# First norm transposed by the DMA engines, first tile's keys and values moved, third norm's transposes moved, two sets of up integers

### What is the reference?

```python
def layer(x, ctx_768, ...):            # x: (64, 256, 256), ctx_768: (64, 77, 192), fp32
    x = x + attn(layernorm(x))         # linear attention: relu(q), relu(k), 16 heads of 16,
                                       #   out = q (k^T v) / (q . sum k), then @ Wout + bout
    x = x + xattn(layernorm(x), ctx)   # softmax attention over 77 context rows, then @ Wo
    x = x + ffn(layernorm(x))
    return x

def ffn(x):                            # 768 hidden, weights 4 bit in blocks of 32, activations 16 bit
    x = act_qdq(x)                     # act_qdq: scale by the largest |value| of the whole tensor, round
    up = act_qdq(x @ lpbq_dequant(w_up).T)
    gate = act_qdq(x @ lpbq_dequant(w_gate).T)
    sig = fixed_qdq_u16(sigmoid(gate))
    gate = act_qdq(gate * sig)
    o = act_qdq(gate * up)
    return o @ lpbq_dequant(w_down).T
```

### Which lines change?

The first norm of every element but the first is halved in its own layout (high half on ScalarE, low half on VectorE, both fp16), and each half is transposed by a DMA transpose from one buffer in SBUF to another, issued by SyncE behind the load of a later element; the transposed halves have a new layout with the tile outermost. Keys and values of tile 0 come ahead of the denominators, where the transposes of the first and third norm stood; those of tile 1 come later. The third norm's transposes come right behind the second's and go to another PSUM bank. VectorE's order is changed to suit. In the feed-forward part the up integers have two sets of buffers, and the gate levels of the last two chunks that GpSimd made are made by VectorE.

```diff
@@ SyncE
+            def first_norm_ready(b):
+                sp.wait_ge(p_q, b)
+                sp.wait_ge(a_xn[0], b + 1)
+                sp.wait_ge(v_xl[0], b + 1)
+
+            def transpose_first_norm():
+                for half, s in enumerate((d_x1h, d_x1l)):
+                    sp.dma_start_transpose(xn1T[half][:].rearrange("p t k c -> p (t k) c"), xn1h[half][:]).then_inc(s, 16)
...
                 if there(b + 3) and not only(b, -2):
                     load_ctx(b + 3, 1 - par)
+                    first_norm_ready(b + 2)
                     load_x(b + 3, 1 - par)
+                elif there(b + 2) and not only(b, -2):
+                    first_norm_ready(b + 2)
+                if there(b + 2) and not only(b, -2):
+                    transpose_first_norm()
                 if there(b - 1):
                     store_xn(b - 1, 1 - par)
@@ VectorE
+            def low_first_norm(b):
+                dve.wait_ge(a_xn[0], b + 1)
+                ge(dve, d_x1l, 16 * (b - 1))
+                vec.scalar_tensor_tensor(out=xn1h[1][:], in0=xn1[:].rearrange("p t d -> p (t d)"), scalar=NUP, in1=xn1h[0][:],
+                                         op0=ALU.mult, op1=ALU.subtract).then_inc(v_xl[0], 1)
...
                 if s:
                     masked_keys(b + 1)
                     linear_attention(b + 1)
+                if there(b + 2) and not only(b, -2):
+                    low_first_norm(b + 2)
...
                 if s:
+                    first_residual(b + 1, 1 - par)
+                    aggregate(1, b + 1)
+                if there(b - 1):
                     normalise(2, b - 1, x2[1 - par], xn3)
...
-                if there(b + 2) and not only(b, -2):
-                    dve.wait_ge(a_xn[0], b + 3)
-                    low(3, xn1T, NUP, v_xl[0])
@@ ScalarE
+            def high_first_norm(b):
+                act.wait_ge(v_xn[0], b + 1)
+                ge(act, d_x1h, 16 * (b - 1))
+                sc.activation(xn1h[0][:], xn1[:].rearrange("p t d -> p (t d)"), ACT.Copy, scale=NUP).then_inc(a_xn[0], 1)
...
-                if there(b + 2) and not only(b, -2):
-                    copy_xn(0, b + 2, 3, xn1T[0], NUP)
@@ TensorE
-                if there(b + 2) and not only(b, -2):
-                    pe.wait_ge(v_xn[0], b + 3)
...
-                    transpose_tiles(3, xn1, p_xn[0])
-                if there(b - 1):
-                    pe.wait_ge(v_xn[2], b)
-                    pe.wait_ge(v_oTl, upto(b + 2))
...
-                    transpose_tiles(0, xn3, p_xn[2])
+                if there(b + 2):
+                    if not only(b, -2):
+                        pe.wait_ge(d_x1h, 16 * (b + 2))
+                    ge(pe, v_oTl, b + 2)
+                    if only(b, -2):
+                        keys_and_values(0, v_xl[0], 1)
+                    else:
+                        keys_and_values(0, d_x1l, 16 * (b + 2))
                 if t_:
                     denominators(b, par)
                     weighted_values(b, par)
-                if there(b + 2):
-                    pe.wait_ge(v_xl[0], b + 3)
-                    ge(pe, v_x1, b + 2)
-                    keys_and_values(1)
                 if s:
                     pe.wait_ge(v_xn[1], b + 2)
                     transpose_tiles(3, xn2, p_xn[1])
+                if there(b - 1):
+                    pe.wait_ge(v_xn[2], b)
...
+                    transpose_tiles(2, xn3, p_xn[2])
                 if only(b, NB - 1):
                     transpose_weights(0)
                 if there(b + 2):
-                    ge(pe, v_oTl, b + 2)
-                    ge(pe, a_xn[2], b)
-                    keys_and_values(0)
+                    ge(pe, v_x1, b + 2)
+                    keys_and_values(1, None, None)
@@ feed-forward: GpSimd, VectorE, ScalarE
-            two_by_two(gp, NCH, pool_levels)
+            two_by_two(gp, NCH - 2, pool_levels)
...
+            late_levels(NCH - 2, 2, 0)
+            gate_level(NCH - 2, 2, 0, NCH // 2 - 1)
             sigmoid_levels(NCH - 1, 0, 1)
-            gate_level(NCH - 2, 2, 0, NCH // 2 - 1)
-            for j in range(NP):
-                gate_level(NCH - 1, j, 1, NCH // 2 - 1)
+            late_levels(NCH - 1, 1, 1)
+            gate_level(NCH - 1, 0, 1, NCH // 2 - 1)
+            late_levels(NCH - 1, 2, 1)
+            gate_level(NCH - 1, 1, 1, NCH // 2 - 1)
+            gate_level(NCH - 1, 2, 1, NCH // 2 - 1)
...
-                vec.tensor_tensor(gs[j][:].rearrange("p a c -> p (a c)"), zl[j], uq[j][:], ALU.mult).then_inc(v_p, 1)
+                vec.tensor_tensor(gs[j][:].rearrange("p a c -> p (a c)"), zl[j], gate_integers(j, par), ALU.mult).then_inc(v_p, 1)
...
+            def up_levels(n, par, use):
+                for j in range(NP):
+                    act.wait_ge(p_f, 2 * NU + n * NP + j + 1)
+                    if isinstance(n, int):
+                        act.wait_ge(v_z, (NCH - 2 + n) * NP + j + 1)
+                    else:
+                        act.wait_ge(v_p, (n - 2) * NP + j + 1)
+                    nc.scalar.activation(gate_integers(j, par).rearrange("p (a c) -> p a c", a=2), pair(j), ACT.Copy,
+                                         scale=sc[:, KU:KU + 1]).then_inc(a_f, 1)
```

More of the change, by code:

```diff
@@ L158, in attention_phase @@
         xn3 = sb("xn3", [P, NT, D], F32)
-        xn1T = [sb(f"xn1T{i}", [P, KC, N], F16) for i in range(2)]
+        xn1T = [sb(f"xn1T{i}", [P, NT, KC, P], F16) for i in range(2)]
+        xn1h = [sb(f"xn1h{i}", [P, NT * D], F16) for i in range(2)]
         xn2T = [sb(f"xn2T{i}", [P, KC, N], F16) for i in range(2)]
@@ L231, in attention_phase @@
         v_xl = [sem(f"v_xl{i}") for i in range(2)]
+        d_x1h, d_x1l = sem("d_x1h"), sem("d_x1l")
         v_oTl, v_o2Tl = sem("v_oTl"), sem("v_o2Tl")
@@ L379, in exact_keys @@
             def exact_keys(b, par):
-                if there(b - 2):
-                    gp.wait_ge(v_xn[2], b - 1)
+                ge(gp, v_x2, b - 1)
                 pool.tensor_tensor(kl[:], kTm[:], kh[:], ALU.subtract).then_inc(g_k, 1)
@@ L460, in body @@
                     ones_columns(b + 1, 1 - par)
+                    exact_keys(b + 1, 1 - par)
                 if there(b - 1):
@@ L463, in body @@
                 if there(b + 1):
-                    exact_keys(b + 1, 1 - par)
                     ln_scale(1, b + 1)
@@ L505, in normalise @@
                 dve.wait_ge(g_rs[i], b + 1)
-                ge(dve, p_xn[i], b)
+                ge(dve, p_xn[i] if i else a_xn[i], b)
                 for t in range(NT):
@@ L585, in low @@
             def low(bank, parts, scale, s):
-                vec.scalar_tensor_tensor(out=parts[1][:].rearrange("p k n -> p (k n)"), in0=ps[:, bank, :], scalar=scale,
-                                         in1=parts[0][:].rearrange("p k n -> p (k n)"), op0=ALU.mult,
+                hi, lo = (t[:].rearrange("p k n -> p (k n)" if len(t.shape) == 3 else "p t k c -> p (t k c)") for t in parts)
+                vec.scalar_tensor_tensor(out=lo, in0=ps[:, bank, :], scalar=scale, in1=hi, op0=ALU.mult,
                                          op1=ALU.subtract).then_inc(s, 1)
+            def low_first_norm(b):
[3 more added lines that the diff above has]
+                                         op0=ALU.mult, op1=ALU.subtract).then_inc(v_xl[0], 1)
             def at_batch(ap, b):
@@ L699, in body @@
                     spread_levels(0)
-                if there(b - 1):
-                    dve.wait_ge(v_x2, b)
-                    stats(2, b - 1, x2[1 - par])
-                    aggregate(2, b - 1)
                 if only(b, NB):
@@ L707, in body @@
                     small_values(b + 1, 1 - par)
+                if there(b - 1):
+                    dve.wait_ge(v_x2, b)
+                    stats(2, b - 1, x2[1 - par])
+                if s:
                     dve.wait_ge(a_oT, b + 2)
                     low(0, oT, VUP, v_oTl)
+                if there(b - 1):
+                    aggregate(2, b - 1)
                 if only(b, NB - 1):
@@ L722, in body @@
                 if s:
-                    first_residual(b + 1, 1 - par)
-                    aggregate(1, b + 1)
-                if there(b + 2) and not only(b, -2):
-                    dve.wait_ge(a_xn[0], b + 3)
-                    low(3, xn1T, NUP, v_xl[0])
-                if s:
                     normalise(1, b + 1, x1[1 - par], xn2)
@@ L731, in body @@
                     block_scales(2)
+                if there(b - 1):
+                    dve.wait_ge(v_xn[2], b)
+                    vec.tensor_reduce(at_batch(xmax, b - 1), xn3[:], AX.XY, ALU.max, apply_absolute_value=True)
                 if t_:
@@ L734, in body @@
                     cross_attention(b)
+                if s:
+                    dve.wait_ge(a_xn[1], b + 2)
+                    low(3, xn2T, NUP, v_xl[1])
                 if only(b, NB - 1):
@@ L739, in body @@
                     stats(0, b + 3, xin[1 - par])
[L740 to L745, removed]
```

(85 more changed lines are left out.)

### What does the profiler show before the change?

The page is one execution under the profiler, slowest core; times in us unless marked ns, Lnnn a source line. Parts: engine busy times, 40 slices in busy tenths (PEclk is TensorE's granted clock), DMA queues, the critical chain, the costliest instruction groups (busy, mean ns, idle before and its releaser), DMA issues. The chain is left out here.

```text
span 2383.8 us, 62984 instructions
## 1 busy us (share of the span) xinstructions
PE 2318.0 (97%) x21818; PEld 1502.4 (63%) x21818; DVE 2031.8 (85%) x3647; ACT 1283.4 (54%) x2063; POOL 870.3 (37%) x1371
## 2 busy tenths in 40 slices
PE   7999999999999999999998799999999899989999
PEld 5677777777777777777776344444444344458888
DVE  7888888888888888888888788889999999986665
ACT  4555555555555555555554477768888544443332
POOL 4444444444444444444444122226777400000000
PEclk9999999999999999999999799999999999999999
DMA  3111111111111111111110377767989898899996
GB/s 104 44 43 43 43 43 43 43 40 40 43 43 43 43 43 43 43 42 40 42 43 28 115 264 270 267 255 241 295 293 295 279 327 305 303 334 333 331 339 242
DMA packets 165054, 361.50 MB, mean 152 GB/s; under 512 B 17420, under 2 KB 57932, under 8 KB 165017
## 3 DMA queue, kind: packets, MB, share of 16 engines
q1 hardware_dynamic: 141128, 293.11, 36.8%
q10 hardware_dynamic: 23888, 67.91, 7.1%
HBM read 184.79 MB, written 176.16 MB: 151 GB/s over the span
## 5 line engine op out<-in xcount | busy, mean ns | idle before, releaser
L1802 PE MATMUL ps<-R,wh 128*128 (+1 forms) x2304 | 693.2, 380 | 6.3 <-DVE R L1496 4.2
L1802 PE MATMUL ps<-R,wl 128*128 (+1 forms) x1152 | 438.1, 380 | 0.0
L1802 PEld LDWEIGHTS ps<-R,wh 128*128 128x128 f16 x2304 | 225.9, 98 | 291.7 <-issue 16.3
L1877 PE MATMUL ps<-wh,R 128*128 128x256 f16 x1536 | 254.0, 274 | 3.7 <-DVE R L1657 3.7
L1877 PE MATMUL ps<-wl,R 128*128 128x256 f16 x768 | 210.5, 274 | 0.0
L597 DVE TENSOR_REDUCE mtile<-ps 128x16 bf16<-128x1280 f32 x128 | 190.9, 1491 | 11.6 <-PE ps L939 11.4
L1802 PEld LDWEIGHTS ps<-R,wl 128*128 128x128 f16 x1152 | 113.0, 98 | 131.3 <-issue 1.4
L358 POOL TENSOR_TENSOR ve<-mv,epst 128x2 f32<-128x2 f32 x192 | 38.3, 199 | 430.3 <-DVE mv L501 430.3
L1749 ACT ACTIVATE uq<-ps,sc 128x1024 int16<-128x1024 f32 x96 | 106.8, 1113 | 140.3 <-PE ps L1802 127.0
L1764 ACT ACTIVATE R<-R 128x1024 f16<-128x1024 int16 x96 | 94.4, 1046 | 155.7 <-PE ps L1877 146.2
L1877 PEld LDWEIGHTS ps<-wh,R 128*128 128x128 f16 x1536 | 151.1, 98 | 22.1 <-DVE R L1657 3.7
(11 more groups left out here) (238 smaller groups left out, 5461.5 us busy)
## 6 DMA issues: line engine op xcount, KB each, us to landing
gate_scratch<-gs ACTq DMA_DIRECT2D x96, 512.0 KB, 3.1
product_scratch<-gs SPq DMA_DIRECT2D x96, 512.0 KB, 4.4
R<-product_scratch SPq DMA_DIRECT2D x96, 512.0 KB, 6.3
gf<-gate_scratch SPq DMA_DIRECT2D x48, 512.0 KB, 4.9
gs<-gate_scratch SPq DMA_DIRECT2D x48, 512.0 KB, 4.8
level_scratch<-gz SPq DMA_DIRECT2D x96, 256.0 KB, 3.6
xf<-level_scratch SPq DMA_DIRECT2D x96, 256.0 KB, 3.6
xin<-in_x SPq DMA_DIRECT2D x64, 256.0 KB, 2.6
```

What stands on the lines that cost most here:

```text
L1802: last = te.matmul(o, lhs[:, w, col:col + P], tokens(n, k, part), start=(k == 0 and q == 0), stop=(k == KC - 1 and q == 2))
L1877: last = te.matmul(o, lhs[par][:, c0:c0 + P], rhs[:, 2, w0:w0 + D], start=(k == 0 and q == 0), stop=(k == FT - 1 and q == 2))
```

### How long did it take before?

| | us |
|---|---|
| kernel before, median of 3 | 2387.54 (2386.15 to 2387.65) |
| profiled execution, its own time / its span | 2385.47 / 2383.8 |
| busy in the span: TensorE, VectorE, ScalarE, GpSimd | 2318.0, 2031.8, 1283.4, 870.3 |
| attention, stretch 100 to 1290 us: TensorE, VectorE, ScalarE, GpSimd busy | 1187.0, 1023.6, 607.8, 543.9 of 1190 |
| the same stretch: granted TensorE clock, DMA share | 1.00, 0.13 |
| product stage, stretch 1900 to 2150 us: TensorE, VectorE busy, DMA share | 240.7, 225.3 of 250, 0.91 |

### What was expected?

The prediction took TensorE to bound the attention stage, and summed 2387.5 - 30 (transposes) + 12 (transfer waits) - 5 (feed-forward gap) = 2364.5 us. It forecast 2365 us, range 2346 to 2412 us.

### What happened to the run time?

The kernel now needs 2.0% more time.

| | us |
|---|---|
| kernel before, median | 2386.87 (2386.15 to 2387.65) |
| kernel changed, median | 2435.32 (2429.00 to 2437.32) |
| ratio | 1.0198, 95% interval 1.0179 to 1.0218 |
| span of the profiled execution, before / changed | 2383.8 / 2427.2 |

The change makes the kernel 2% slower, some 48 us. The two profiled spans differ by 43.4 us. Nearly all of it is in the attention stage: TensorE's transpose of the row maxima of the softmax comes at 1357.1 us for the last element instead of 1315.8 us, though for the first element it comes at almost the same time (43.5 and 43.8 us), so 63 elements cost 41.6 us more, 0.66 us each.

A forecast was written before the change was run, and what follows sets the result against it.

The forecast's parts named there:

- The step on the landing: Attention stage: transposed first-norm halves land at about 734 to 735 us; TensorE waits 0.2 us per element, some 12 us.
- The strongest counter-case that the prediction named: Attention stage: transfers queue fully behind the load, land 1.2 us late every element; about 2427 us; chance of slower 0.32.
- The step on TensorE staying full: Attention stage: four transposes off TensorE save about 0.48 us per element, about 30 us for 63, if it stays full.
- The step on the feed-forward part: Feed-forward: ScalarE's 3.69 us idle before the first up integers, with TensorE's product stage after it, nearly closes; about 5 us.

### Why the kernel became slower, and where the prediction went wrong

**Main cause.** TensorE waits about 0.9 us per element for the transposed halves of the first norm, some 57 us for 63 elements, and the transposes taken off it were worth 0.48 us, some 30 us. Both transfers are issued only when VectorE has finished the low half, behind a load of 256 KB. In one element of its trace the high half was issued 0.72 us after the low half was ready and reached TensorE 2.83 us after that, 0.7 us too late; the low half, issued 1.25 us later still because a transposing transfer holds the issuing queue that long, cost only 0.06 us more. With the same transposing transfers, but the high half issued as soon as it exists and ahead of the 256 KB load, the kernel took 2381.6 us instead of 2435.3 us, 0.3% below the kernel before. With plain transfers in their place, which leaves the transposition out of the computation, and the load behind them it took 2379.9 us. Both keep the new order of TensorE's and VectorE's work. So the wait for the transfers is what made the change a loss; this is shown, not argued.

**Not the kind of transfer alone, nor the load alone.** Plain transfers behind the load landed 2.7 us after issue, transposing ones with the load behind them 2.5 us, and each step alone left the kernel at 2418 to 2419 us. Only plain transfers without the load ahead landed after 2.1 us. Either cause is enough to keep a half late, so taking one away shows only part of the price of both. The Trainium skill (DMA: Bandwidth & Descriptors, Rules for kernel authors) says to issue a transfer early and to wait for it late, so that the fixed cost overlaps with compute. The runs agree: issuing the high half 3 us earlier, ahead of the 256 KB load, so that the low half no longer stood behind it, was worth 54 us.

**The step on the landing failed by its size.** The prediction saw 2.7 us between the low half being ready and TensorE wanting the first keys and values, took the transfers to run like plain ones and to overlap the 256 KB load, and set the wait at 0.2 us per element, 12 us in all; its own landing times, 734 to 735 us where 734.0 us was wanted, allowed up to 1 us. It measured about 0.9 us, some 57 us. The slack was sized well: 2.84 us in the changed kernel (733.10 to 735.94). But the high half took 3.55 us from the low half being ready to TensorE starting on it. The load did not hide it: even plain transfers behind the load landed only 2.7 us after issue, against 2.1 us without it. And no row had a price for the transposing transfers, so they were charged like plain ones: 2.5 us to land without the load, and 2.51 us of issue for two instead of 1.13 us. The strongest counter-case that the prediction named, transfers too late for every element and 2427 us, had the right mechanism and should have been the main case. Its nearness to the measured 2435.3 us is partly luck: it had transfers 1.2 us late where 0.9 us was measured, none of the 0.26 us per element of other losses below, and a gain of 5 us in the feed-forward part that did not come.

**The step on TensorE staying full failed too.** Four transposes were rightly worth 0.48 us, but "30 us if TensorE stays full" supposed that nothing else in an element would grow. With no transfer waited for (plain transfers, the load behind them), an element became only 0.19 us shorter, 12 us in 63. About 0.1 us went ahead of the denominators, where the last pair of keys and values takes 0.52 us to the next start instead of 0.43 us. Another 0.16 to 0.18 us went to the second norm's queries, which wait 0.24 to 0.26 us for a low half where they waited 0.08 us: keys and values in the place of the transposes take 1.30 us where those took 0.97 us, so denominators, their reciprocal and VectorE's work behind it come later. With keys and values moved behind the weighted values, so that TensorE waited for no transfer, the denominators came before the exponentials and lost 0.42 us: the kernel took 2387.4 us, the same as before. In the two runs that kept the new order without waiting for transfers the whole change was worth 7.0 and 8.5 us, not 30.

**The step on the feed-forward part took the wrong engine's idle time.** The prediction counted ScalarE's idle 3.69 us, and the chain that switches to TensorE at 1879.34 us, as a gap of 5 us on TensorE. The integers behind that idle time were also not the first: ScalarE had made two pairs from 1872.19 us on, and waited for the third. TensorE had not stopped: its own timeline in the kernel before shows it working from 1866.70 us through four pairs of PSUM banks and idle for 0.16 us.

```profile
1878.81 0.38 PE L1802 MATMUL ps<-R,wh 128*128 x1
1879.34 0.39 PE L1802 MATMUL ps<-R,wh 128*128 x1 [0.16 <-ACT uq L1749]
```

The up and product stages together gained 1.0 us. A chain of waits tells where it changed engines, not that the engine it changed to was idle.

**What stays open.** Some 2.9 us of the difference between the two profiled spans arose between the last element's row maxima (41.3 us later) and the up stage (44.2 us later), 2.3 us of it before the gate stage started (1392.17 against 1348.53 us). With plain transfers and the load behind them the way from those row maxima to the gate stage was 3.0 us longer than in the kernel before. No run looked for the reason. Why transposing transfers take 2.5 us without the 256 KB load ahead, where plain ones take 2.1 us, was not taken apart, nor was the 0.1 us ahead of the denominators. That the late low half of the second norm follows from the later denominators is read from the order of the work; no run changed it alone, but the wait was absent where the denominators came first.

### What carries over to other kernels?

Before work is moved from the bounding engine to a transfer, write down when its data exist, when they are wanted, and what stands ahead of the transfer in its queue; if the slack is near the flight time of any transfer in the trace, the likeliest case is a wait in every iteration. Issue each half when it exists, not when the last one does. And work taken off a full engine is worth only the distance to the next wait: look up how far behind the next operands are before crediting it in full.

### What did the runs show of the hardware?

A DMA transpose of 128 x 512 fp16 values from SBUF to SBUF held SyncE's queue 1.19 to 1.25 us, where a plain transfer of the same 128 KB held it about 0.56 us and a load or store of 256 KB 0.33 to 0.37 us. By the median the transpose landed 2.6 to 2.7 us after issue where both halves went out behind a 256 KB load, and 2.5 us with that load behind them; the plain one landed after 2.7 us behind the load and 2.1 us without it.
